# Routing of the last chunks spread over the shared expert's steps, batches of 2, 3 and 2, and a finer pacing of POOL

### What is the reference?

```python
y = rmsnorm(x, norm_w)
x = x + conv3(y) + ssm_scan(tanh(a), b * y)
z = rmsnorm(x, mlp_norm_w)
x1 = layernorm(x_in + x + (silu(z @ w_gate + b_gate) * (z @ w_up + b_up)) @ w_down + b_down)
scores = sigmoid(x1 @ gate_w.T)          # 64 experts in 8 groups
# the 4 groups with the highest sum of their two best, then the 8 best experts in them
rw = normalised scores of those 8, times 2.5, else 0
routed = sum_e rw[:, e] * ((silu(x1 @ Wg[e].T) * (x1 @ Wu[e].T)) @ Wd[e].T)
shared = (silu(x1 @ Sg.T) * (x1 @ Su.T)) @ Sd.T
out = layernorm(x1 + routed + shared)
```

### What does the change do?

Batches are of 2, 3 and 2 chunks. Chunks 0 to 4 are routed in the front, 5 to 7 in the shared expert's steps. Sums of three chunks stand in the quads and of four in the dense stage, where it was four and three. The plan of POOL's DMAs has other times and more of PE's semaphores, SLACK is 6 where it was 12, and POOL may wait at each indirect DMA, where it was at every fourth. The first expert tile waits for all sums of the shared expert but the last. Left out below: the mirrored conditions in ACT's and DVE's front steps.

```diff
@@ -59,7 +59,7 @@
 GONE = -3e38
 FAR = float(1 << 20)
-BATCHES = (3, 2, 2)
+BATCHES = (2, 3, 2)
 NBAT = len(BATCHES)
 FIRST = [sum(BATCHES[:b]) for b in range(NBAT + 1)]
 LAST = [f - 1 for f in FIRST[1:]]
...
@@ -70,48 +70,70 @@
 NQ = ET0[-1] // QUAD
 Q0 = [e // QUAD for e in ET0]
 UN = 4
-SUM_AT = (14, 17, 21, 24)
+SUM_AT = (16, 19, 23)
 WT = 2
 NS = NC - 1
 NST = NS * CT
+ROUTED = 5
 HI = I // 2
 NJ = E * I // P
-SUMS_IN_DENSE = {8: 4, 22: 5, 36: 6}
-STATS_IN_DENSE = {0: 0, 1: 1, 2: 2, 3: 3, 16: 4, 30: 5, 43: 6}
+SUMS_IN_DENSE = {3: 3, 12: 4, 22: 5, 36: 6}
+STATS_IN_DENSE = {0: 0, 1: 1, 2: 2, 11: 3, 20: 4, 30: 5, 43: 6}
 ROOT_AT = (5, 31)
 assert sum(BATCHES) == NS and WT * UN // 2 == UN and SUM_AT[0] >= NST // WT and P == 2 * E and NJ == HI
 FILL_PARTS = 4
-GROUP = 4
-assert K == 2 * GROUP and CT == GROUP
 STEP = 1.27
-SLACK = 12.0
+SLACK = 6.0
 SCATTERS = NS * CT * K
-FRONT_END = (32, 52, 74, 97, 128, 148, 169, 190)
-SHARED_AT, SHARED_STEP = 215.0, 2.8
-QUADS_AT, QUAD_STEP = 262.0, 3.05
-POOL_AT = 114.0
+EVERY = 1
+POOL_AT = 86.0
+FRONT_END = {2: 76.0, 3: 106.0, 4: 127.0, 5: 146.0, 6: 165.0, 7: 181.0}
+SHARED_AT = 191.0
+QUADS_AT = 240.0
 def progress():
     steps = []
+
+    def step(when, kind, count, most):
+        if count <= most:
+            steps.append((when, kind, count))
+
+    for c, end in FRONT_END.items():
+        late = 11.0 if c == EARLY + 1 else 0.0
+        step(end - 9.7, "p_gu", NM * c + 1, NM * NC)
+        step(end - 7.4, "p_x1", c, NC)
+        step(end - 5.7, "p_gu", NM * c + 2, NM * NC)
+        step(end - 1.7, "p_gu", NM * c + 3, NM * NC)
+        step(end, "p_gu", NM * c + 4, NM * NC)
+        step(end + 5.3 + late, "p_dn", c + 1, NC)
+        step(end + 6.2 + late, "p_rs", c + 2, NC)
+        step(end + 7.4 + late, "p_yT", c + 3, NC)
+    at = SHARED_AT
     for c in range(NC):
-        for m in range(NM):
-            steps.append((FRONT_END[c] - 2.5 * (NM - 1 - m), "front", NM * c + m + 1))
-    for n in range(SJ * NC):
-        steps.append((SHARED_AT + SHARED_STEP * n, "shared", n + 1))
+        step(at + 2.0, "p_sh", SJ * c + 1, SJ * NC)
+        step(at + 3.8, "p_sh", SJ * c + 2, SJ * NC)
+        step(at + 5.8, "p_sd", c, NC)
+        at += 6.3
     at = QUADS_AT
     for b in range(NBAT):
         at = max(at, POOL_AT + STEP * FIRST[b + 1] * CT * K + 4.0)
         for q in range(Q0[b], Q0[b + 1]):
-            at += QUAD_STEP
-            steps.append((at, "quad", q + 1))
+            step(at + 0.5, "p_tx", q + 3, NQ)
+            step(at + 1.7, "p_eg", q + 2, NQ)
+            step(at + 2.15, "p_th", q + 1, NQ)
+            step(at + 3.05, "p_eo", q, NQ)
+            at += 3.05
+    at += 4.0
     for j in range(NJ):
-        steps.append((at + 5.0 + 2.65 * j, "dense", j + 1))
-    return steps
+        step(at + 1.75, "p_dg", j + 3, NJ)
+        step(at + 2.65, "p_dd", j + 1, NJ)
+        at += 2.65
+    return [s for s in sorted(steps) if s[2] > 0]
 def due(n):
...
@@ -504,7 +526,8 @@
             kept = [None]
-            signal = {"front": p_gu, "shared": p_sh, "quad": p_eo, "dense": p_dd}
+            signal = {"p_gu": p_gu, "p_x1": p_x1, "p_dn": p_dn, "p_rs": p_rs, "p_yT": p_yT, "p_sh": p_sh, "p_sd": p_sd,
+                      "p_tx": p_tx, "p_eg": p_eg, "p_th": p_th, "p_eo": p_eo, "p_dg": p_dg, "p_dd": p_dd}
             def keep_pace(n):
...
@@ -522,7 +545,7 @@
                         g.indirect_dma_start(
                             out=xs[b], out_offset=bass.IndirectOffsetOnAxis(ap=slots[:, c:c + 1], axis=0),
                             in_=x1r[:, t, :], in_offset=None).then_inc(d_scat[b], 16)
-                        if k % GROUP == GROUP - 1:
+                        if (c + 1) % EVERY == 0:
                             keep_pace(c + 1)
             def gather(c, i, k):
...
@@ -542,7 +565,9 @@
                         pool.wait_ge(s_acc, CT * K * (c - 2) + CT * (k + 1))
                     for i in range(CT):
                         gather(c, i, k).then_inc(d_gat[c % 2][k], 16)
-                    keep_pace(SCATTERS + c * CT * K + (k + 1) * CT)
+                        n = (c * K + k) * CT + i + 1
+                        if n % EVERY == 0:
+                            keep_pace(SCATTERS + n)
         @block.tensor
         def _(pe):
...
@@ -592,7 +617,8 @@
                 pe.wait_ge(s_sq2, k + 1)
                 if k >= 2:
-                    pe.wait_ge(s_sc, k - 1)
+                    pe.wait_ge(s_sc, min(k - 1, ROUTED))
+                    pe.wait_ge(s_root2, k)
                 for i in range(CT):
                     ins = mm(MI[:, M_SS + i:M_SS + i + 1], x2q[:, i * P:(i + 1) * P], ones[:, 0:1], start=True,
                              stop=True)
...
@@ -636,6 +662,8 @@
             def logits(c):
                 pe.wait_ge(s_x1T, c + 1)
+                if c > ROUTED:
+                    pe.wait_ge(s_sc, c)
                 for i in range(CT):
                     ins = mm(MI[:, M_LG + i * E:M_LG + (i + 1) * E], x1T(c)[:, i * P:(i + 1) * P], gatew_sb[:, :],
                              start=True, stop=True)
...
@@ -701,9 +729,9 @@
                     logits(c)
                 if mlp:
                     mlp_block(k - 1, 1)
-                if route and c != EARLY:
+                if route and c != EARLY and c < ROUTED:
                     logits(c)
-                if c >= 1 and c - 1 != EARLY:
+                if c >= 1 and c - 1 != EARLY and c - 1 < ROUTED:
                     ranks(c - 1)
                 if mlp:
                     mlp_block(k - 1, 2)
...
@@ -754,35 +782,38 @@
             def shared_down(c):
                 pe.wait_ge(s_sh, SJ * (c + 1))
                 if c == 0:
+                    pe.wait_ge(s_x1T, NC)
+                elif c == 1:
                     pe.wait_ge(s_v, NC)
-                elif c == 1:
-                    pe.wait_ge(s_sc, NC)
                 else:
                     pe.wait_ge(s_res, c - 1)
-                dst = MI if c % 2 else OT
+                dst = OT if c % 2 else XT
                 for i in range(CT):
                     tok = slice(i * P, (i + 1) * P)
                     for j in range(SJ):
                         ins = mm(dst[:, tok], hs[0:I, j, tok], sd_sb[:, j, :], start=(j == 0), stop=(j == SJ - 1))
                 ins.then_inc(p_sd, 1)
-            shared_block(0, 0)
-            shared_block(0, 1)
-            transpose_x1(NS, NC + 1)
-            logits(NS)
-            shared_block(1, 0)
-            shared_block(1, 1)
-            shared_down(0)
-            ranks(NS - 1)
-            starts(NBAT - 1)
-            shared_block(2, 0)
-            shared_block(2, 1)
-            shared_down(1)
-            tile_experts(NBAT - 1)
-            for c in range(3, NC):
+            for c in range(NC):
                 shared_block(c, 0)
                 shared_block(c, 1)
-                shared_down(c - 1)
+                if c == 0:
+                    transpose_x1(NS, NC + 1)
+                    logits(5)
+                else:
+                    shared_down(c - 1)
+                if c == 2:
+                    logits(6)
+                if c == 3:
+                    ranks(5)
+                if c == 4:
+                    logits(NS)
+                if c == 5:
+                    ranks(6)
+                if c == 6:
+                    starts(NBAT - 1)
+                if c == 7:
+                    tile_experts(NBAT - 1)
             shared_down(NC - 1)
             def weight_starts(q, which, size):
...
@@ -846,7 +877,7 @@
                 if not (isinstance(q, int) and q == 0):
                     down(q - 1, u + 3)
-            pe.wait_ge(s_x1T, NC)
+            pe.wait_ge(s_res, NC - 1)
             pe.wait_ge(s_woff, NBAT)
             pe.wait_ge(s_expw, 32)
             tr_x(0, 0)
...
@@ -1095,15 +1126,15 @@
             root_v(NS)
             norm_v(NS)
             nc.scalar.preload_act_table(ACT.Silu)
-            shared_silu(0, 0)
-            shared_silu(0, 1)
-            take_x1(NS)
-            nc.scalar.preload_act_table(ACT.Sigmoid)
-            scores(NS)
-            nc.scalar.preload_act_table(ACT.Silu)
-            for c in range(1, NC):
+            for c in range(NC):
                 for j in range(SJ):
                     shared_silu(c, j)
+                if c == 0:
+                    take_x1(NS)
+                if c in (0, 2, 4):
+                    nc.scalar.preload_act_table(ACT.Sigmoid)
+                    scores(5 + c // 2)
+                    nc.scalar.preload_act_table(ACT.Silu)
             for b in range(NBAT):
                 act.wait_ge(d_fill[b], 16 * FILL_PARTS)
...
@@ -1410,40 +1441,30 @@
                 acc = x_all if c < NS else x1r
                 dve.wait_ge(p_sd, c + 1)
-                v.tensor_tensor(flat(acc[:, span(c), :]), (MI if c % 2 else OT)[:, :], flat(x1r[:, span(c), :]),
+                v.tensor_tensor(flat(acc[:, span(c), :]), (OT if c % 2 else XT)[:, :], flat(x1r[:, span(c), :]),
```

(42 more changed lines are left out.)

### What did one profiled run look like?

The page is one execution under the profiler, slowest core; times in us unless marked ns, Lnnn a source line. Parts: engine busy times, 40 slices in busy tenths (PEclk is TensorE's granted clock), DMA queues, the critical chain, the costliest instruction groups (busy, mean ns, idle before and its releaser), DMA issues.

```text
span 910.2 us, 13663 instructions
## 1 busy us (share of the span) xinstructions
PE 710.6 (78%) x3792; PEld 558.7 (61%) x3793; DVE 485.2 (53%) x1223; ACT 342.1 (38%) x673; POOL 459.3 (50%) x471
## 2 busy tenths in 40 slices
PE   3988675776447888879788888877888897999895
PEld 2555543454224587777778777777877886556462
DVE  4588743675413645445445456434424443686677
ACT  6785252454211143333334333323433432442152
POOL 6000374664745646556554655545655555667630
PEclk9999886887769889899989898978997997999897
DMA  8999910100120146555555555555665555321110
GB/s 271 429 313 334 370 77 29 44 38 30 53 78 35 43 138 180 154 154 172 159 150 166 143 160 149 162 149 149 167 169 147 164 153 164 119 80 46 41 46 23
DMA packets 141798, 128.49 MB, mean 141 GB/s; under 512 B 11542, under 2 KB 127086, under 8 KB 141294
## 3 DMA queue, kind: packets, MB, share of 16 engines
q1 hardware_dynamic: 127430, 98.73, 34.8%
q0 software_dynamic: 14336, 29.39, 10.4%
HBM read 56.77 MB, written 71.30 MB: 141 GB/s over the span
## 4 chain that ended last, share of the span: by engine, by line
PE 49%; another core or an unknown queue 17%; DVE 15%; issue 11%; ACT 7%; DMA 0%; DVEq 0%; ACTq 0%; SPq 0%
PE GU L815 11%; PE OT L835 10%; PE XT L804 5%; PE GU L872 4%; PE HT L824 4%; PE GU L873 3%; PE XT L881 3%; DVE arena L1228 2%; PE GU L750 2%; PE GU L605 1%; PE GU L751 1%; PE GU L606 1%; DVE arena L1466 1%; PE MI L766 1%
## 5 line engine op out<-in xcount | busy, mean ns | idle before, releaser
L522 POOL DMA_INDIRECT xs_dram<-x1r,slots x224 | 225.6, 1007 | 248.7 <-DVE slots L1330 83.6
L530 POOL DMA_INDIRECT arena<-os_dram,slots x224 | 219.0, 978 | 159.6 <-PE OT L835 67.3
L1457 DVE TENSOR_TENSOR mlpw_sb<-GU,mlpw_sb 128x352 f32<-128x352 f32 x104 | 54.5, 524 | 225.0 <-ACT mlpw_sb L1069 136.0
L815 PE MATMUL GU<-wgu_sb,arena 128*128 x832 | 158.6, 338 | 2.2 <-issue 1.9
L835 PE MATMUL OT<-wd_sb,arena 88*128 x832 | 128.0, 302 | 23.6 <-issue 12.0
L815 PEld LDWEIGHTS GU<-wgu_sb,arena 128*128 128x128 f32 x832 | 137.7, 207 | 8.9 <-issue 8.9
L835 PEld LDWEIGHTS OT<-wd_sb,arena 88*128 88x128 f32 x832 | 113.1, 211 | 36.3 <-issue 35.8
L1079 ACT ACTIVATE ol<-OT 128x512 f32<-128x512 f32 x104 | 62.2, 598 | 165.5 <-remote 85.3
L824 PE MATMUL HT<-ident,mlpw_sb 128*88 128x128 f32 x416 | 68.4, 291 | 36.5 <-DVE arena L1466 33.5
L804 PE MATMUL XT<-ident,arena 128*128 128x128 f32 x416 | 70.2, 295 | 15.5 <-ACT arena L1062 12.6
L1062 ACT ACTIVATE arena<-XT 128x512 f32<-128x512 f32 x104 | 61.9, 595 | 50.5 <-remote 27.5
(11 more groups left out here) (182 smaller groups left out, 908.7 us busy)
## 6 DMA issues: line engine op xcount, KB each, us to landing
arena<-xs_dram SPq DMA_DIRECT2D x104, 256.0 KB
os_dram<-ol SPq DMA_DIRECT2D x104, 256.0 KB
xs_dram<-ol SPq DMA_DIRECT2D x8, 2048.0 KB, 51.2
xs_dram<-ol SPq DMA_DIRECT2D x4, 2560.0 KB, 17.8
wgu_sb<-wgu_dram SPq DMA_DIRECT2D x1, 5632.0 KB
xs_dram<-x1r,slots POOLq DMA_INDIRECT x224
arena<-os_dram,slots POOLq DMA_INDIRECT x224
wd_sb<-wd_dram SPq DMA_DIRECT2D x1, 2816.0 KB
```

Of the source, the lines that this page charges most:

```text
L522: g.indirect_dma_start(out=xs[b], out_offset=bass.IndirectOffsetOnAxis(ap=slots[:, c:c + 1], axis=0), in_=x1r[:, t, :], in_offset=None).th ...
L530: return g.indirect_dma_start(out=gbuf[:, c % 2, i, k, :], out_offset=None, in_=os[batch_of(c)], in_offset=bass.IndirectOffsetOnAxis(ap=sl ...
L815: ins = mm(GU[:, 2 * r + i // 2, (i % 2) * 2 * I:(i % 2 + 1) * 2 * I], xg[:, r, i * P:(i + 1) * P], wgu_sb[:, bass.ds(at[i], 2 * I)], star ...
```

### What were the times without the change?

| what | value |
|---|---|
| median of 3 runs | 914.21 us (905.65 to 925.3) |
| the profiled execution | 912.08 us, span 910.2 us, mean granted clock 0.884 |
| busy: PE, DVE, ACT, POOL | 710.6, 485.2, 342.1, 459.3 us |
| POOL's indirect DMAs | scatters from 104.7 to 494.3 us, gathers from 499.1 to 873.0 us |
| one indirect DMA on POOL, busy | 967 ns (scatter), 952 ns (gather), the median |
| one add of a gathered row (DVE L1506) | 343 ns, 224 times |
| shares of the chain that ended last | PE 49%, another core or an unknown queue 17%, DVE 15%, issue 11%, ACT 7% |
| last silu table load of the front (ACT L1041) | 224.9 us |

### Did it help?

Faster: a run takes 7.8% less time than it did.

The changed kernel took 843.39 us (median of 10 runs, 838.42 to 847.46) where the kernel before took 917.59 us in the same runs: a ratio of 0.9218, 95% interval 0.9174 to 0.9262. The profiled execution took 840.99 us, span 839.2 us.

What follows compares the result with a forecast made beforehand. Up to the first quad, stretches with nearly all engines idle beside POOL were taken to bound the kernel, more than arithmetic. 914 - 24 (stalls) - 12 (routing) - 5 (quads) + 2 (dense sums) gave about 875 us, between 850 and 900.

Steps and rivals of the forecast that it cites:

- Stretches without work beside POOL: Ahead of the first quad, 133 to 148, 201 to 210, 244 to 262 us: late instructions while POOL issues without gap; 42 us.
- All ahead of the first quad: Claim that the whole 42 us of standstill lies before the first expert quad at 317.4 us.
- the third step: In the expert quads: smoother pacing saves a few us, say 5.
- Halving the slack and comparing at every DMA shortens the stalls: Ahead of the quads: POOL pauses after some 6 us of lateness instead of 12 and more; 24 of 42 us off.
- moved routing takes off 12: Front: routing of chunks 5 and 6 moves to where DVE idles beside the shared expert; two steps, 6 us each.
- The dense stage loses 2 us to eight more rounds of sums: Dense stage: 32 adds of 343 ns, 11 us of DVE, mostly hidden; plus 2 us.
- What is saved ahead of the quads moves the end one for one: Quads run at about 4.2 us each, PE 83% busy, so savings ahead of 317 us shorten the total equally.
- The strongest way to the other side: Unbroken DMAs starve engines from about 86 us, routing lengthens shared steps by its front saving: about 925 us; no separate chance.

### Why was the prediction right in its direction and wrong in its size?

**The main cause: POOL's indirect DMAs, issued without a gap for long, stop the other engines, and the change makes POOL pause sooner and more often.** POOL compares itself with PE and waits where PE is late. The change made this comparison finer in three ways: at each DMA instead of every fourth, with a slack of 6 us instead of 12 (how late PE may be by the plan before POOL waits), and with more of PE's semaphores. With this comparison alone put into the kernel before, its order of work untouched, the time fell from 915.69 to 830.42 us. With everything of the change but the comparison it rose to 944.39 us. With no pacing at all the changed kernel took 1195.49 us (one run): 30 us passed there in which POOL issued 25 DMAs and not one instruction ran on PE, DVE or ACT.

- *Stretches without work beside POOL, 42 us ahead of the first expert quad, are stalls that a pause of POOL ends.* The kind of stall was right: in the run without pacing, PE went from 8.0 us busy in 30 to 24.1 in the next 30 when POOL ran out of scatters. The 42 us are the whole length of three stretches, in which PE was busy 14.8 us; in the last, of 18 us, it was busy 9.3. "All ahead of the first quad" was wrong, as the third step shows. That the stalls are instructions that arrive late is not shown, and the transfers of instructions below speak against it.
- *Halving the slack and comparing at every DMA shortens the stalls; that takes off 24 us ahead of the quads, and moved routing takes off 12.* The sum of 36 us measured 29.0 (first quad at 317.4, now 288.4 us). The new comparison alone brought the first quad to 297.9 us, 19.5 us of it. The order of work adds 9.5 us to that, but only beside the new comparison: with the old one the first quad came 7.3 us later than before. No run moves the routing alone.
- *In the quads smoother pacing is worth about 5 us.* This is the step that failed, and it carries the miss: it measured 42.0 us (451.4 to 409.4), and 60.4 us with the new comparison alone (391.0). The forecast read one row of 450 us, PE 83% busy at clock 0.90, as an engine near its limit. In rows of 10 us PE swung between 100% and 58%, and parts ran at the lower clock level after such dips: the same kind of stall, cut to a few us by POOL's waits. Of the 60.4 us, 33.5 were PE's idle time and 26.9 its busy time, for the same matmuls, while the granted clock rose from 0.90 to 0.98. A quad took 4.21 us before, 3.83 after, 3.67 with the new comparison alone, and 3.00 where POOL was silent.
- *The dense stage loses 2 us to eight more rounds of sums.* It measured 0.0 us (141.4 both times). DVE was busy 106.2 us there instead of 98.3, and this did not lengthen the stage.
- *What is saved ahead of the quads moves the end one for one.* The stages agree with it, as the 29.0 us were not lost again behind the first quad; no run changes that stage alone.
- *The strongest way to the other side, unbroken DMAs starving the engines as before and routing lengthening the shared expert's steps, to about 925 us.* It is real, but the finer comparison outweighs it. With the old comparison the new order cost 3.8% (1.0379, interval 1.0252 to 1.0505), and 23.8 of the 37.8 us by which that profile is longer lie in the quads, 7.3 ahead of them. With the new comparison the new order reads 843.4 against 830.4 us, though these two were timed beside different runs and the intervals of their ratios (0.9174 to 0.9262 and 0.9021 to 0.9232) overlap.

Spacing and slack act together. With a comparison at only every fourth DMA the changed kernel took 872.59 us, with the slack back at 12 us it took 871.67 us, and 843.39 us with both new. The two losses add up to some 57 us, but with both put back and the semaphores coarse again it is 101 us (944.39). The other 44 us belong to the finer semaphores or to the three acting together; no run separates them.

Where the new order loses shows in the quads, 409.4 us against 391.0. With a first batch of two chunks, POOL runs out of gathers and waits 20.22 us for the end of the batch of three; behind its plan, it finds every comparison met, gathers without a gap, and from 570 us on PE is busy 3.2 us of the next 20. With the plan moved by 18 us from that wait on, the stall was gone and the kernel still took 847.82 us, as the quads after it ran slower (4.08 us each from 640 to 690 us, instead of 3.67) and the dense stage took 147.0 us. That the lost 20 us of POOL are paid either way is argued from this, not shown by a run of its own.

How the stall comes about stays open, but two ways can be held against the traces. One is bandwidth. By the Trainium skill, "DMA: Bandwidth & Descriptors", section "Issuing engines are not separate DMA queues", transfers from all issuing engines interleave on the same 16 DMA engines. Their bandwidth is not what ran out here: the stall at 320 to 350 us without pacing had a DMA share of 0.13 and 50 GB/s, and the undisturbed quads 0.64 and 176 GB/s. The other is the supply of instructions. By the Trainium skill, "Runtime: NRT & Kernel Launch", section "Instruction fetch mechanics", each sequencer fetches its next instructions through a DMA queue of its own, mostly hidden. The traces have these transfers, on two queues of kind instruction. In the run without pacing (packets, MB, share of the 16 engines):

```profile
q8 instruction: 13, 0.21, 0.1%
q14 instruction: 19, 0.16, 0.0%
```

Each took at most 1.5 us there and in the kernels before and after. By their start times these stalls have none of them: without pacing none starts between 259.9 and 387.0 us, and PE worked again from 370 us; in the kernel before none between 349.2 and 468.4 us, though PE fell to 63, 63 and 61% in three of its rows of 10 us (from 390, 430 and 450 us); in the changed kernel none between 541.7 and 618.4 us, around its one stall in the quads. Of the three stretches that the forecast read, one has such a transfer, at 246.8 us. So a late transfer of instructions does not explain the stalls without one. Nor do they begin at once: with gathers issued without a gap from 563 us PE went on until 570, and with scatters without a gap from 237 us it was still busy 6.6 us of the 10 from 250.

### What carries over to other kernels?

Where POOL issues many indirect DMAs beside other engines, look at windows of 10 us, not at the share of a whole stage: PE at 60% in one window and full but at the lower clock in the next, with waits that name no releaser, was the mark of this stall here. It costs twice, in idle time and in the clock after it. Make POOL's stream pause often and soon, by waits on the step that the compute engine has actually reached, and check that the plan still holds POOL back after each place where POOL had to wait. Test such a pacing apart from the reordering that it comes with: here it was worth 85 us alone, and the reordering added nothing to it that the runs show.

### What did the hardware show beyond expectation?

- The stall can be total, and pauses decide over it. With scatters 1.27 us apart and no pause, PE, DVE and ACT did nothing for 30 us; in the quads of the changed kernel, 158 DMAs in 260 us (one in 1.65 us) left PE 90% busy.
- A comparison that is already met does not help. From 563 to 589 us the changed kernel issued 21 gathers 1.26 us apart, with comparisons between them that all held, and PE all but stood from 570 us on.
- In the deepest stall, without pacing, the 16 DMA engines were busy only 0.13 of the time (320 to 350 us), and from 259.9 to 387.0 us no transfer started on the two instruction queues.
- The clock follows the stalls: granted 0.50, the level of 1.2 GHz, in the 30 us without an instruction, and 0.59 in the one stall in the changed kernel's quads, against 0.99 before it. After a stall the engine works on at the lower level for a while: 0.50 in the whole 10 us from 590, with PE busy 7.4 of them.
